# Adding the expert results onto x by accumulating transfers instead of by engine sums

### Which function is being tuned?

```python
def _L0_ffn_ref(x, Wg, W1, W2, W3):
    gate_logits = jnp.einsum('bsd,ed->bse', x, Wg)
    top_v, top_i = jax.lax.top_k(gate_logits, TOP_K)
    ...
    gating = jax.nn.softmax(sparse_logits, axis=-1)
    h1 = jnp.einsum('bsd,ehd->bseh', x, W1)
    h2 = jnp.einsum('bsd,ehd->bseh', x, W2)
    hidden = jax.nn.silu(h1) * h2
    expert_out = jnp.einsum('bseh,edh->bsed', hidden, W3)
    return jnp.einsum('bsed,bse->bsd', expert_out, gating)
x = L0_attn_u
x = _layernorm(x + _L0_attn_ref(x, ...), axis=-1)
x = _layernorm(x + _L0_ffn_ref(x, ...), axis=-1)
```

### Which lines change?

For batches 0 to 4, GpSimd issues two transfers per batch from `y_rows` straight into x in SBUF, each with `accum_op=ALU.add`: one for each token's first result row, and four slots later, once the first has landed, one for the second. The loads into `y_two` and the two sums by an engine stay for batches 5 to 7 alone. The wait for the scattered rows of the first group moves from SyncE's queue to GpSimd's; `MIX_AT` comes two slots earlier and the statistics one slot later. After the last slot the statistics of batches 3 and 4 stand together, ahead of the sums of batch 5.

```diff
-        MIXED = group_of.count(0) - 1
+        MIXED = group_of.count(0)
...
-            return slots[0] + 7 + 8 * b
-        PAIR_AT, ADD_AT, STATS_AT = 1, 3, 5
+            return slots[0] + 5 + 8 * b
+        SECOND_AT, STATS_AT = 4, 8
...
-                for b in range(MIXED + 1):
-                    if s == MIX_AT(b):
-                        load_y(b)
...
-            for b in range(MIXED + 1, B):
-                load_y(b)
+            for b in range(MIXED, B):
+                for r in range(Y_RING):
+                    wait(sp, y_saved[r], 16 * (-(-(S - r) // Y_RING)))
+                sp.dma_start(y_of(b), y_v[b]).then_inc(y_loaded[b], 16)
...
-            def pair(b):
-                wait(pool, y_loaded[b], 16)
-                y = y_of(b)
-                nc.gpsimd.tensor_tensor(y[:, :, 1, :], y[:, :, 1, :], y[:, :, 0, :], ALU.add).then_inc(mix_paired, 1)
-
-            def add_rows(b):
-                wait(pool, mix_paired, b + 1)
-                wait(pool, x1_loaded, 16)
-                nc.gpsimd.tensor_tensor(x1_of(b), x1_of(b), y_of(b)[:, :, 1, :], ALU.add).then_inc(mix_added, 1)
+            def add_choice(b, k):
+
+                if k == 0:
+                    last = first_slot[group_of[b]] + slots[group_of[b]]
+                    for r in range(Y_RING):
+                        wait(pool, y_saved[r], 16 * (-(-(last - r) // Y_RING)))
+                    wait(pool, x1_loaded, 16)
+                else:
+                    wait(pool, y_first[b], 16)
+                nc.gpsimd.dma_start(x1_of(b), y_v[b][:, :, k, :], accum_op=ALU.add).then_inc((y_first, y_second)[k][b], 16)
...
-                    if s == MIX_AT(b) + PAIR_AT:
-                        pair(b)
-                    if s == MIX_AT(b) + ADD_AT:
-                        add_rows(b)
+                    if s == MIX_AT(b):
+                        add_choice(b, 0)
+                    if s == MIX_AT(b) + SECOND_AT:
+                        add_choice(b, 1)
...
             def mix_stats_of(b, j):
-                wait(dve, mix_added, b + 1)
+                if b < MIXED:
+                    wait(dve, y_second[b], 16)
+                else:
+                    wait(dve, mix_added, b - MIXED + 1)
...
-            mix_moments_of(EARLY)
+            for b in range(EARLY, MIXED):
+                mix_moments_of(b)
+            for b in range(EARLY, MIXED):
+                mix_offset(b)
             for b in range(MIXED, B):
-                pair(b)
-                if b != MIXED + 1:
-                    mix_offset(b - 1)
-                add_rows(b)
+                dve.wait_ge(y_loaded[b], 16)
+                y = y_of(b)
+                nc.vector.tensor_tensor(y[:, :, 1, :], y[:, :, 1, :], y[:, :, 0, :], ALU.add).then_inc(mix_paired, 1)
+                if b > MIXED:
+                    mix_offset(b - 1)
+                dve.wait_ge(mix_paired, b - MIXED + 1)
+                nc.vector.tensor_tensor(x1_of(b), x1_of(b), y[:, :, 1, :], ALU.add).then_inc(mix_added, 1)
                 mix_moments_of(b)
-                if b == MIXED:
-                    mix_offset(b)
```

More of the change, by code:

```diff
@@ L27 @@
 ROW_RING = 16
-Y_BATCHES = 5
 NOWHERE = float(1 << 30)
@@ L233, in build @@
         x1 = room.take("x1", [P, B * NT, D])
-        y_two = sb("y_two", [P, Y_BATCHES, NT, 2, D])
+        LATE_Y = B - group_of.count(0)
+        y_two = sb("y_two", [P, LATE_Y, NT, 2, D])
         mix_moments = sb("mix_moments", [P, B, NT, 2])
@@ L275, in build @@
         x1_loaded = sem("x1_loaded")
-        y_loaded = [sem(f"y_loaded{i}") for i in range(B)]
+        y_first = [sem(f"y_first{i}") for i in range(B - LATE_Y)]
+        y_second = [sem(f"y_second{i}") for i in range(B - LATE_Y)]
+        y_loaded = {b: sem(f"y_loaded{b}") for b in range(B - LATE_Y, B)}
         mix_paired, mix_added = sem("mix_paired"), sem("mix_added")
@@ L304, in build @@
         y_v = y_rows[0:DUMP].rearrange("(b n p k) d -> b p n k d", p=P, n=NT, k=2)
-        y_of = lambda b: y_two[:, b % Y_BATCHES]
+        y_of = lambda b: y_two[:, b - (B - LATE_Y)]
         x1_of = lambda b: x1[:, b * NT:(b + 1) * NT, :]
@@ L486, in group_sorted @@
                             sp.wait_ge(sent, scattered_before(b, NT))
[L488 to L494, removed]
             def store(b):
@@ L512, in _ @@
                 load_slot(s, s % X_RING)
-                for b in range(MIXED + 1):
-                    if s == MIX_AT(b):
-                        load_y(b)
-                    if b < EARLY and s == NORMAL_AT[b] + NT + 5:
+                for b in range(EARLY):
+                    if s == NORMAL_AT[b] + NT + 5:
                         store(b)
@@ L1232, in _ @@
             act.preload_act_table_set(EXP_LN)
+            for b in range(EARLY, MIXED):
+                mix_deviation(b)
             for b in range(EARLY, B):
-                mix_deviation(b)
+                if b >= MIXED:
+                    mix_deviation(b)
                 for j in range(NT if b < B - 1 else NT // 2):
@@ L1610, in normalise_tile @@
                 return nc.vector.tensor_scalar(tile, tile, mix_rs[:, b, j:j + 1], mix_off[:, b, j:j + 1], ALU.mult, ALU.add)
[L1612 to L1620, removed]
             low_x(0, 0)
```

### What does the profiler show before the change?

How to read it: one execution, slowest core, us unless ns; L and a number is a source line. 1 busy time by engine, 2 the same in 40 slices (tenths; PEclk the granted TensorE clock), 3 DMA queues, 4 the chain that set the end, 5 groups by cost and what they waited for, 6 DMA issues and landing times.

```text
span 946.1 us, 15423 instructions
## 1 busy us (share of the span) xinstructions
PE 780.2 (82%) x4275; PEld 604.6 (64%) x4275; DVE 809.4 (86%) x1342; ACT 528.5 (56%) x1148; POOL 686.7 (73%) x596
## 2 busy tenths in 40 slices
PE   5587887977987987978879578999998999999950
PEld 2244445655555556546537457999998999998940
DVE  1399979889999999899899996799698777889877
ACT  2566459349367475665574266555554555545745
POOL 3069877556789888888888587688888887898630
PEclk9677787697786895995985565999999999999975
DMA  1375435435456455456457383222327423433345
GB/s 36 130 305 159 156 114 160 150 131 177 144 159 189 156 169 176 151 154 189 149 158 251 124 260 98 66 77 80 95 78 225 124 80 111 153 106 105 82 142 169
DMA packets 97393, 135.73 MB, mean 143 GB/s; under 512 B 11472, under 2 KB 73568, under 8 KB 96480
## 3 DMA queue, kind: packets, MB, share of 16 engines
q1 hardware_dynamic: 85584, 112.49, 38.0%
q0 software_dynamic: 8704, 17.97, 5.6%
q10 hardware_dynamic: 3024, 4.29, 1.5%
HBM read 106.72 MB, written 28.00 MB: 142 GB/s over the span
## 4 chain that ended last, share of the span: by engine, by line
PE 41%; ACT 16%; POOL 14%; DVE 13%; issue 12%; DMA 3%; POOLq 0%; DVEq 0%; ACTq 0%
PE ps_y L723 7%; POOL prod L598 6%; PE ps_b L744 4%; PE ps_s L675 4%; PE ps_b L855 4%; DVE state L1281 3%; ACT decay L996 3%; PE ps_s L893 3%; PE ps_s L688 3%; PE ps_b L857 3%; PE ps_b L883 3%; PE ps_b L856 3%; POOL y_rows L633 3%; PE ps_s L895 2%; PE ps_s L756 2%
## 5 line engine op out<-in xcount | busy, mean ns | idle before, releaser
L598 POOL TENSOR_TENSOR prod<-state,c_all 128x1024 f32<-128x1024 f32 x128 | 315.1, 2462 | 139.7 <-DVE state L1281 129.9
L1281 DVE TENSOR_TENSOR_SCAN state<-decay,ps_b 128x1024 f32<-128x1024 f32 x128 | 292.3, 2283 | 3.1
L723 PE MATMUL ps_y<-ident,prod 128*128 128x128 f32 x1024 | 175.7, 327 | 13.6 <-ACT yz L1087 13.6
L723 PEld LDWEIGHTS ps_y<-ident,prod 128*128 128x128 f32 x1024 | 139.7, 168 | 70.7 <-issue 63.6
L633 POOL DMA_INDIRECT y_rows<-y_slot,y_row x144 | 150.0, 1041 | 45.9 <-DVE y_slot L1559 28.0
L1272 DVE TENSOR_TENSOR ps_b<-dtx,ps_b 128x1024 f32<-128x1024 f32 x128 | 156.1, 1220 | 31.0 <-PE ps_b L744 30.2
L996 ACT ACTIVATE decay<-dt,a_dn 128x1024 f32<-128x1024 f32 x128 | 142.3, 1141 | 31.7 <-DVE state L1281 30.4
L744 PE MATMUL ps_b<-bc_split,pick 64*128 64x512 f32 x256 | 115.1, 536 | 44.9 <-DVE state L1281 40.8
L576 POOL DMA_INDIRECT x_sorted<-x_row,place x128 | 130.8, 1022 | 29.2 <-issue 27.8
L1182 ACT ACTIVATE act<-ps_b 128x341 f32<-128x341 f32 x144 | 65.7, 456 | 145.6 <-PE ps_b L857 144.4
L855 PE MATMUL ps_b<-w_hi,x_hi 128*128 x288 | 112.1, 389 | 10.3 <-DVE x_lo L1543 9.6
(11 more groups left out here) (204 smaller groups left out, 1309.9 us busy)
## 6 DMA issues: line engine op xcount, KB each, us to landing
c_all<-c_rows SPq DMA_DIRECT2D x128, 512.0 KB, 3.8
x_slot<-x_sorted SPq DMA_DIRECT2D x144, 65.0 KB
y_two<-y_rows SPq DMA_DIRECT2D x8, 1024.0 KB, 5.9
u_in<-in_L_attn_u_dram SPq DMA_DIRECT2D x8, 512.0 KB, 7.3
u_res<-in_L_attn_u_dram SPq DMA_DIRECT2D x8, 512.0 KB, 5.9
x_rows<-x_row SPq DMA_DIRECT2D x8, 512.0 KB, 3.8
out_dram<-x SPq DMA_DIRECT2D x8, 512.0 KB
raw<-in_L_ffn_W_dram SPq DMA_DIRECT2D x2, 1365.0 KB, 11.2
```

The lines of the kernel that those rows point to most:

```text
L598: nc.gpsimd.tensor_tensor(prod[:, n % RING, :], state[:, n % RING, :], c_all[:, n % C_RING, :], ALU.mult).then_inc(prod_ready, 1)
L723: ins = nc.tensor.matmul(ps_y[:, j * P:(j + 1) * P], prod[:, n % RING, j * P:(j + 1) * P], ident[:], is_transpose=True, start=n == 0 and j ...
L1281: nc.vector.tensor_tensor_scan(state[:, n % RING, :], decay[:, n % RING, :], ps_b[n % 2][:], 0.0, ALU.mult, ALU.add).then_inc(state_ready, 1)
```

### How fast was the old version?

| | |
|---|---|
| time, median of 3 runs | 945.21 us (944.78 to 952.2) |
| profiled execution, its own time | 947.98 us |
| profiled execution, span | 946.1 us |
| busy: TensorE, VectorE, ScalarE, GpSimd | 780.2, 809.4, 528.5, 686.7 us |
| GpSimd's sums for batches 0 to 3 | 4 x 2.40 and 4 x 2.40 us |
| VectorE's sums for batches 4 to 7 | 4 x 1.19 and 4 x 1.22 us |

### Did it help?

The edit saved 0.6% of the run time.

| | before | after |
|---|---|---|
| time, median of 14 runs each | 948.83 us | 942.97 us |
| lowest and highest | 944.78 and 952.2 us | 940.68 and 946.51 us |
| ratio, 95% interval | | 0.994 (0.9921 to 0.9958) |
| span of the profiled execution | 946.1 us | 941.8 us |

The kernel became 0.6% faster, 4.0 to 7.5 us by the interval. The median of before over the 14 runs lies 3.6 us above that of the three runs known at the prediction.

What follows compares the result with a forecast made beforehand. TensorE was taken to pace the slots, disturbed by GpSimd (17.3 us per eight slots against 16.7). From 945.2 us, 2.7 for the slots and 0.7 for the tail gave 941.8; predicted 942 us, 8 in 10 between 938.5 and 958.

Steps and rivals of the forecast that it cites:

- The cause: Expert slots, 806 to 874 us: GpSimd's two 2.40 us sums per batch disturb TensorE, which idles 3.17 of 68 us.
- The slots' term: Expert slots: TensorE's extra idle between 806 and 874 us, 3.17 - 0.42 = 2.7 us, comes back.
- The issue's cost: GpSimd in the slots: a transfer issue costs about a scatter's, 1.04 us, so eight slots need 14.6 us.
- The strongest counter-case: Slots: GpSimd's issue grows to some 4 us with 1024 pieces, eight slots take 20.5 us, ending near 960 us.
- The tail's term: After the last slot: batch 4's sums leave VectorE, but the loads' landing limits the gain to 0.7 us.
- the bound of 1.1 us: Tail: loads issued at 915.82 land at 921.2 earliest, batch 5's pair sum begins at 922.29; at most 1.1 us gained.
- A rival, SyncE's queue: Slots: loads and their wait in SyncE's queue hold up rows; issuing later would save 2 to 3 us; no chance given.

Runs made afterwards that it cites:

- the extra sums on GpSimd: The kernel after, with a 128x1024 sum on unread scratch data added on GpSimd behind each of the ten accumulating transfers: 965.2 us, ratio 1.0179.

### Why the prediction held, and which step failed

The measured time, 942.97 us, lies 1 us from the 942 predicted, inside the range of 938.5 to 958. But the gain was larger than forecast: 5.9 us (4.0 to 7.5) against 3.4. The kernel before turned out at 948.83 us over 14 runs, not 945.2, and that hides most of the difference. So that the time came out this close is partly luck.

**Main cause.** GpSimd's two 2.40 us sums for each of batches 0 to 3 held up VectorE, and with it TensorE, while the last 56 of the 144 expert slots ran. From VectorE's result reduce of slot 88 to that of slot 143 it was 118.79 us before and is 113.74 us with the change, 5.05 us less. With GpSimd's sums left out and nothing put in their place it was 115.17 us, and the kernel's time fell by 0.3% (0.1 to 0.5%). The rest of the gain, 1.50 us by the traces, lies in the tail, behind the last slot.

**The cause was right; the way it acts was only half there.** The prediction set GpSimd's load per eight slots, 17.3 us, against TensorE's 16.7, an excess of 0.6 us for each batch. This doesn't make every slot longer: they take 2.07 us in both kernels but for a few. For batches 0 to 2 it is lost in one stop each. In program order VectorE waits for GpSimd's add onto x ahead of the batch's statistics (1.01, 0.89 and 0.92 us), which costs 0.7 us each at slots 99, 107 and 115, 2.1 us in all. At batch 3 more is lost than GpSimd's excess, and the prediction had no step for it: two 16-column operations of VectorE stood 1.54 and 1.57 us, until GpSimd's sums of batch 3 had ended (2.5 us at slots 120 and 122). With batch 3's sums alone left out the slots took 2.5 us less, 2.4 of it there. With the adds for batches 0 to 2 one slot sooner two of the three first losses went and the third shrank to 0.15 us, but GpSimd fell some 0.5 us further behind with each batch, the held operation lasted 2.96 us instead of 1.54, and the time stayed, ratio 0.9993: what is not lost at one meeting is mostly lost at a later one.

**The slots' term was too small.** It was 2.7 us, from TensorE's idle time; it measured 5.05 us. Busy time was the wrong column. Matmul ends are modelled, and a stretch with stops in it still shows as busy. The count beside it, 490 matmuls in 68 us where the kernel after runs 522, gives 32 x 34/261 = 4.2 us, near the 4.3 us measured up to slot 131. The other 0.7 us fell at slots 132 and 143. With GpSimd's sums left out the losses at both stayed, and the runs don't show their cause.

**The issue's cost was too low, without harm.** The issue of one accumulating transfer was taken at a scatter's 1.04 us; it costs GpSimd some 1.7 us. Eight slots then take GpSimd 8 x 1.56 + 2 x 1.7 = 15.9 us, still under 16.7. The strongest counter-case, an issue of 4 us, did not come about. The transfers landed in 6.4 to 7.6 us, inside the four slots between first and second, and VectorE waited for one once, 0.46 us.

**The tail's term was too small too.** It was 0.7 us, at most 1.1, and measured 1.50, from the last reduce to the pair sum of batch 5. That the loads' landing limits it was right: in the kernel after VectorE waits 0.72 us for batch 5's load. But the bound of 1.1 us took the loads as issued at the same time as before. They are issued sooner, 3.02 us after the start of the last reduce instead of 3.67, because the last scatter follows it after 0.70 us instead of 1.35. All kernels built on the one before have 1.35 or 1.36 there, both built on the one after 0.70; why is open. With batch 4's sums put back on VectorE in the kernel after, the tail was 0.73 us longer and the time, 943.16 us, indistinguishable, so taking those sums off is worth at most 0.73 us.

**A rival, SyncE's queue, was ruled out.** With the loads of the expert results issued four slots later in the kernel before, the time was 1.0014 of before and the losses stayed.

### What carries over to other kernels?

Where an engine off the main path runs a few per cent over the pace of the others, look for the places where a pacing engine meets it, by a semaphore ahead of work that others need, or by an operation that suddenly takes ten times its usual time. Softening one meeting doesn't help while the backlog remains; take the work away. And to size what comes back from a slowed stretch, count the instructions of a steady pattern against an undisturbed stretch, and lay two traces over each other at a repeated operation rather than at fixed times.

### What did the runs show of the hardware?

**VectorE held by GpSimd.** An operation with two SBUF inputs over 128x16 that takes 0.15 to 0.19 us elsewhere took 1.54 and 1.57 us in the kernel before, and 2.96 us with the adds one slot sooner, when GpSimd ran a two-input sum over SBUF, and ended with that sum. Beside GpSimd's other sums, VectorE's operations that read TensorE's results (the tiles ps_, which lie in PSUM) and its statistics kept their usual times, some 0.57, 0.55 and 0.42 us in a slot and 0.26 us for statistics. In the 2.96 us case the hold began 0.57 us ahead of the sum's recorded start; what held it until then the trace does not show. The Trainium skill, "SBUF — State Buffer", section "SBUF: two separate sides", says that VectorE and GpSimd share a pair of ports as an exclusive lock, taken for a whole instruction, and that a VectorE operation with two SBUF inputs contends for it against a GpSimd operation that reads SBUF. By that rule an operation held by a sum that began first ends just after it; the trace of the kernel before agrees, 862.20 against 862.15 us and 867.68 against 867.63. With the extra sums on GpSimd also single-input operations of VectorE (0.16 us elsewhere) took 3.05 and 3.24 us; they ended within 0.04 us of GpSimd's sum, and began 0.39 and 0.56 us ahead of its recorded start. By the recorded starts VectorE was first there and in the 2.96 us case, and by the rule it would then have gone ahead; why it was held all the same the traces don't show.

**The accumulating transfers took more time of the DMA engines than the loads in whose place they stand.** Queues between 788 and 947 us (packets, MB, share of 16 engines' time), first of the kernel before, then of the kernel after:

```profile
q1 hardware_dynamic: 23696, 15.85, 34.1%
q0 software_dynamic: 1920, 3.94, 7.5%
```

```profile
q0 software_dynamic: 12352, 9.25, 34.1%
q1 hardware_dynamic: 18640, 10.67, 24.0%
```

5.2 MB left the one queue and took 10.1 points of the engines' time with them; 5.3 MB came to the other and brought 26.6 points. But the pieces differ too: 5,056 packets left, about 1 KB each, and 10,432 came, about 512 bytes each. So how much of it is the adding and how much the smaller pieces is not shown. VectorE waited for such a transfer once, 0.46 us. In a kernel whose transfers are already dense it could cost more; no run here shows it.
